# Key transposes of the second sequence behind the next pair's latent, with phase 1's lists reordered

## The chip, the cores and the metric

One core of a Trainium2 chip runs the whole program. The metric is the device time of one execution in us; lower is better. The engines are named as in the profile: TensorE is PE, VectorE is DVE, ScalarE is ACT, GpSimd is POOL, and SyncE, which issues nearly all DMAs here, is SP.

## The reference

32 sequences of 128 tokens, 1024 wide, in float32. Each is normalised, scaled and shifted by a projection of its condition, projected to queries, and through a latent of 256 to the keys and values of 4 heads; queries and keys are rotated; 16 heads attend; the result is projected and added to x.

```python
proj = t_emb @ W_ada.T + b_ada
h = (x - mu) * jax.lax.rsqrt(var + LN_EPS)
h = h * (1.0 + scale[:, None, :]) + shift[:, None, :]
q = (h @ Wq.T)...
c_kv = h @ Wkd.T
k = (c_kv @ Wku.T)...
v = (c_kv @ Wvu.T)...
q = q * cos + _rotate_half(q) * sin
k = k * cos + _rotate_half(k) * sin
attn = jax.nn.softmax(scores, axis=-1)
out = y.transpose(0, 2, 1, 3).reshape(B, T, C) @ Wo.T
return x + out
```

The sequences are short enough (128 tokens) that the mask hides nothing.

## The kernel before, in words

**Numbers.** Every product runs in three passes of a 4-byte type: high part times high part, high times low, low times high (`passes`, whose matmuls are issued at L937; transposes are issued at L929). So each left operand is split into a high part, which ACT copies, and a low part, which POOL or DVE subtracts. h is split into a_hi and a_lo (`h_high` on ACT, `h_low` on POOL). The query projection is done for a pair of sequences by seven half-size block products instead of eight (A11_B11, A12_B21, S1_T1, S2_T2, S4_B22, S3_T3, A22_T4); their sums of blocks of h are made by POOL (`make_sum`) and split by ACT (`s_high`) and DVE (`s_low`).

**Stages.** A set-up loads the weights, projects the condition with W_ada in eight blocks (`load_ada`, `project`, `turn`, `scale_and_shift`) and splits the weights. Phase 1 goes over 16 pairs of sequences (p0 to p15): the latent, the seven products, keys and values (`kv`), the rope, and the split of both. It stores queries to q_dram, keys and values with their low parts to kv_dram, and, beside that, prepares the output weights in units (`load_chunk`, `unit_sum`, `unit_high`, `unit_low`, `store_unit`). Phase 2 is the attention over the same pairs, with the output projection.

**Order.** Every engine has a list of calls written out by hand: a start for p0 and p1, a `pair_step` that a loop of the engine repeats, a passage from p15 into the attention (r0 to r2 are its first pairs), and an `attention_step`. Engines run their lists strictly in order and wait on semaphores that count finished steps; a late step holds all that stands behind it on that engine. SP's list is the order in which the transfers enter its queue.

**The steps around the change.** For each sequence s of a pair, `kv` writes keys and values to one bank. `v_high` (ACT, L1428) copies the values into the tile kvout; it waits until the store of the sequence before has left kvout (kv_stored), because there is only one kvout. `k_multiply` (DVE, L1840) waits for v_high, `k_add` for k_multiply (L1850 writes k_rope). `k_transposes` (PE, L985) waits for k_add and for `kt_low` of the sequence before. `kt_high` (ACT) and `kt_low` (DVE, L1819) write the transposed keys into kvout, and `store_kv` (SP, L404) sends kvout to kv_dram, 768 KB. In the loop before, k_transposes of the second sequence is the last call of PE's `pair_step` (L1166).

`load_x` (L381) brings a sequence's x for the statistics (`statistics`, `aggregate` on DVE, `deviation` on ACT, which also stores the two numbers of each token to stat_dram); `load_stat` brings them back, spread over the partitions; `load_xt` brings the transposed x, which POOL normalises in place (`normalize`, two instructions, L677 for all of POOL's arithmetic) and ACT scales into h (`modulate`). `add_snapshot` (DVE, L1853) adds two products and waits for the second of them; `q_multiply` and `q_add` rotate the queries. `zero` (POOL, L750) clears kvout once. `pick` copies a sequence's scale and shift.

```python
def k_transposes(s):
    pe.wait_ge(k_roped, s.count(1, 1))
    wait(pe, kt_split, s.count(1, 0))
    transposes(ps_tr, ...).then_inc(kt_done, 1)
def v_high(s):
    act.wait_ge(kv_done, s.count(1, 1))
    wait(act, kv_stored, s.count(16, 0))
```

Of the kernel before, what the change touches and what calls it, by code (L numbers as in the profile page):

```python
# [29 lines left out]
HALF = KD // 2  # L30
# [6 lines left out]
A11_B11, A12_B21, S1_T1, S2_T2, S4_B22, S3_T3, A22_T4 = range(7)  # L37
# [94 lines left out]
def build(nc, x, x_t, cond_t, w_ada_t, b_ada, wq_t, wkd_t, wkv_t, wo_t, cos_q, sin_q, cos_k, sin_k,  # L132
          stat_dram, q_dram, kv_dram, wo_dram, out):
    ctx = ExitStack()
    with ctx:
# [243 lines left out]
        def _(sp):  # L379
# [138 lines left out]
            p0, p1, p2, p3, p4, p5 = Pair(0, 0), Pair(0, 1), Pair(1, 0), Pair(1, 1), Pair(2, 0), Pair(2, 1)  # L518
# [24 lines left out]
            load_x(p2.seq(0))  # L543
            load_stat(p1.seq(0))
            load_xt(p1.seq(0), 0)
            load_chunk(p0)
            load_xt(p1.seq(0), 1)
            store_unit(p0, 1)
            load_x(p2.seq(1))
            load_stat(p1.seq(1))  # L550
            store_q(p0, 0)
            load_xt(p1.seq(1), 0)
            store_unit(p0, 2)
            load_x(p3.seq(0))
            load_xt(p1.seq(1), 1)
            store_kv(p0.seq(0))
            store_q(p0, 1)
            store_unit(p0, 3)
            load_x(p3.seq(1))
            load_xt(p2.seq(0), 0)  # L560
            load_stat(p2.seq(0))
            store_q(p0, 2)
            load_xt(p2.seq(0), 1)
            store_q(p0, 3)
            load_x(p4.seq(0))
            store_unit(p1, 0)
            store_kv(p0.seq(1))
            load_stat(p2.seq(1))
            load_xt(p2.seq(1), 0)
            load_x(p4.seq(1))  # L570
            store_unit(p1, 1)
            load_xt(p2.seq(1), 1)
            store_kv(p1.seq(0))
            store_q(p1, 0)
            load_x(p5.seq(0))
            store_unit(p1, 2)
            store_q(p1, 1)
            load_xt(p3.seq(0), 0)
            load_xt(p3.seq(0), 1)
# [35 lines left out]
            load_q(r0.seq(0))  # L615
            load_chunk(p15)
            store_unit(p14, 3)
            load_wo(A11_B11)
            store_kv(p15.seq(0))
            store_unit(p15, 0)  # L620
            load_kt(r0.seq(0))
            store_q(p14, 3)
            load_wo(A12_B21)
            store_q(p15, 0)
            load_v(r0.seq(0))
            store_unit(p15, 1)
            load_kt(r0.seq(1))
            load_q(r0.seq(1))
            load_wo(S1_T1)
            store_unit(p15, 2)  # L630
            store_kv(p15.seq(1))
            store_q(p15, 1)
            load_q(r1.seq(0))
            load_v(r0.seq(1))
            load_kt(r1.seq(0))
            load_wo(S2_T2)
# [3 lines left out]
            load_wo(S4_B22)  # L640
# [3 lines left out]
            load_residual(r0)  # L644
            load_q(r2.seq(0))
            load_kt(r2.seq(0))
# [28 lines left out]
        def _(pool):  # L675
# [117 lines left out]
            h_low(p0.seq(1), 0)  # L793
            pick(p1.seq(0))
            pick(p1.seq(1))
# [7 lines left out]
            zero()  # L803
            normalize(p1.seq(0), 1)
            h_low(p1.seq(0), 0)
            normalize(p1.seq(1), 0)
            h_low(p1.seq(0), 1)
            normalize(p1.seq(1), 1)
            h_low(p1.seq(1), 0)
            unit_sum(p1, 0)  # L810
            pick(p2.seq(0))
            h_low(p1.seq(1), 1)
            make_sum(p1, 0)
            make_sum(p1, 1)
            make_sum(p1, 2)
            make_sum(p1, 3)
            unit_sum(p1, 1)
            normalize(p2.seq(0), 0)
            normalize(p2.seq(0), 1)
            unit_sum(p1, 2)  # L820
            pick(p2.seq(1))
            h_low(p2.seq(0), 0)
            pick(p3.seq(0))
            normalize(p2.seq(1), 0)
            h_low(p2.seq(0), 1)
            normalize(p2.seq(1), 1)
            h_low(p2.seq(1), 0)
            unit_sum(p1, 3)

            def pair_step(p):  # L830
                ahead, far = p.moved(1), p.moved(2)
                h_low(p.seq(1), 1)
                make_sum(p, 0)
                make_sum(p, 1)
# [14 lines left out]
                h_low(ahead.seq(1), 0)  # L849

# [7 lines left out]
            p15 = Pair(7, 1)  # L858
# [4 lines left out]
            make_sum(p15, 2)  # L863
            unit_sum(p15, 0)
            make_sum(p15, 3)
            unit_sum(p15, 1)
            unit_sum(p15, 2)
            unit_sum(p15, 3)
            normalize_probs(r0.seq(0), 0)
            normalize_probs(r0.seq(0), 1)  # L870
            normalize_probs(r0.seq(0), 2)
# [1477 lines left out]
```

## Time and profile before

| what | value |
|---|---|
| runs before the change | 1119.75 us median of 3 (1119.59 to 1124.05) |
| the profiled execution | 1117.24 us, of which the span of the profile is 1115.4 us |
| mean granted clock of TensorE | 0.983 of full speed |
| PE busy | 1040.4 us, 93% of the span |
| DVE, ACT, POOL busy | 73%, 69%, 68% |
| DMA | 203.86 MB, 183 GB/s in the mean |

Views used: the page's head gives the busy time of each engine. The list of waits says for which releaser an engine stood idle, in total. The timeline lists instructions by start; square brackets hold the idle time ahead of one and what ended it. The chain of waits follows the work that ended last backwards, step by step. The windows give each engine's busy time in a stretch, the granted clock of TensorE (1.00 is 2.4 GHz, 0.50 is 1.2 GHz) and the busy share of the DMA engines with their GB/s. Matmuls overlap in the pipeline, so one's cost is taken from start to start. Set-up: about 0 to 58 us; phase 1: to about 560 us; attention: to the end.

### The profile page before, as it was taken

The page shows a single profiled execution, that of the slowest core. Times are in us where ns is not written, and L with a number is a line of the kernel's source. Part 1 is how long each engine was busy: PE and PEld are TensorE (multiplying, and loading weights), DVE is VectorE, ACT ScalarE, POOL GpSimd, SP SyncE. Part 2 cuts the span into 40 slices and gives each one's busy share as a digit, 9 for nine tenths or more (in the row PEclk, how much of TensorE's full clock was granted, in tenths as well). Part 3 has the DMA queues.
Part 4 walks back from the last instruction along what each step waited for, and adds up shares of the span by engine and source line. Part 5 has one row for each costly group of instructions (what it writes and reads, how often), then busy time and mean ns, then how long its engine had stood idle before and what let it go on. Part 6 is the DMA issues. An engine that isn't in the chain of part 4 may idle for free.

```text
span 1115.4 us, 20446 instructions
## 1 busy us (share of the span) xinstructions
PE 1040.4 (93%) x5664; PEld 867.7 (78%) x5664; DVE 812.0 (73%) x1374; ACT 765.9 (69%) x2266; POOL 754.9 (68%) x632
## 2 busy tenths in 40 slices
PE   4598999989998989999989999999999999999997
PEld 2277877778787777788768888888888888888876
DVE  2788988787888777787697666776666766666762
ACT  3676766666666556665498877778778778777771
POOL 0598878677877677797246766566765567665664
PEclk9789999999999999999999999999999999999999
DMA  9948766567665665655996434423434335344321
GB/s 339 334 118 211 236 197 201 168 190 226 207 197 165 201 169 170 199 186 193 321 388 275 171 133 171 139 99 139 161 140 169 98 110 169 133 168 151 124 85 57
DMA packets 86084, 203.86 MB, mean 183 GB/s; under 512 B 12816, under 2 KB 31376, under 8 KB 83600
## 3 DMA queue, kind: packets, MB, share of 16 engines
q1 hardware_dynamic: 80704, 203.06, 54.7%
q10 hardware_dynamic: 5328, 0.17, 0.3%
q8 instruction: 24, 0.39, 0.2%
q14 instruction: 28, 0.23, 0.1%
HBM read 129.77 MB, written 73.43 MB: 182 GB/s over the span
## 4 chain that ended last, share of the span: by engine, by line
PE 64%; DMA 15%; DVE 7%; ACT 5%; issue 4%; POOL 3%; SPq 2%; DVEq 0%; ACTq 0%; POOLq 0%
PE bank L937 51%; DMA kv_dram<-kvout 8%; PE bank L929 7%; PE bank L1096 3%; PE bank L1097 3%; DMA ada1b<-w_ada_t 2%; DMA cut_raw<-wo_t 2%; DMA stat_dram<-mv 1%; POOL xt L677 1%; ACT probs L1505 1%; ACT h L1360 1%; DVE bank L1837 1%; DMA xin<-x_in 1%; DVE kvout L1783 1%; DVE cut_out L1783 1%
## 5 line engine op out<-in xcount | busy, mean ns | idle before, releaser
L937 PE MATMUL bank<-w_hi,a_hi 128*128 128x512 f32 x896 | 360.8, 403 | 17.0 <-POOL a_lo L677 13.1
L937 PE MATMUL bank<-w_hi,a_lo 128*128 128x512 f32 x896 | 352.1, 393 | 0.0
L937 PE MATMUL bank<-w_lo,a_hi 128*128 128x512 f32 x896 | 351.5, 392 | 0.0
L937 PEld LDWEIGHTS bank<-w_hi,a_hi 128*128 128x128 f32 x896 | 169.0, 189 | 56.2 <-POOL a_lo L677 14.7
L677 POOL TENSOR_TENSOR xt<-xt,stat 128x512 f32<-128x512 f32 x124 | 187.2, 1518 | 33.6 <-DMA xt<-x_t 28.8
L937 PEld LDWEIGHTS bank<-w_hi,a_lo 128*128 128x128 f32 x896 | 168.6, 188 | 37.1
L677 POOL TENSOR_TENSOR probs<-probs,rsum 128x512 f32<-128x512 f32 x128 | 132.6, 1041 | 95.5 <-DVE rsum L1947 95.3
L937 PEld LDWEIGHTS bank<-w_lo,a_hi 128*128 128x128 f32 x896 | 169.2, 189 | 30.2
L1505 ACT ACTIVATE probs<-bank,negmax 128x128 f32<-128x128 f32 x512 | 180.9, 373 | 8.0 <-DVE negmax L1941 7.4
L677 POOL TENSOR_TENSOR a_lo<-y,a_hi 128x512 fp32r<-128x512 f32 x96 | 123.9, 1291 | 84.4 <-ACT a_hi L1327 84.4
L1965 DVE TENSOR_TENSOR y<-bank,y_corr 64x512 f32<-64x512 f32 x128 | 86.8, 678 | 65.4 <-ACT y_corr L1327 64.7
L1941 DVE TENSOR_REDUCE negmax<-bank 128x4 f32<-128x512 f32 x128 | 87.7, 685 | 63.4 <-PE bank L937 62.9
L677 POOL TENSOR_TENSOR a_lo<-h,a_hi 128x512 fp32r<-128x512 f32 x64 | 89.2, 1402 | 58.9 <-ACT a_hi L1327 58.9
L1327 ACT ACTIVATE y_corr<-bank 64x512 f32<-64x512 f32 x128 | 76.3, 596 | 68.9 <-PE bank L1097 66.7
L1360 ACT ACTIVATE h<-xt,mod_now 128x128 f32<-128x128 f32 x240 | 98.8, 483 | 35.6 <-POOL xt L677 29.6
L1505 ACT ACTIVATION_READ_ACCUMULATOR probs<-bank,negmax 128x1 f32 x512 | 108.6, 212 | 0.0
L1327 ACT ACTIVATE a_hi<-h 128x512 fp32r<-128x512 f32 x128 | 79.1, 627 | 37.3 <-POOL h L677 27.4
L937 PE MATMUL bank<-kt_in,qt_hi 128*128 128x256 f32 x512 | 101.1, 290 | 0.5 <-DVE qt_lo L1783 0.3
L1979 DVE TENSOR_TENSOR x_res<-bank,x_res 128x512 f32<-128x512 f32 x112 | 76.3, 682 | 30.5 <-PE bank L937 30.0
L1327 ACT ACTIVATE pt_hi<-bank 128x512 fp32r<-128x512 f32 x128 | 76.3, 596 | 25.4 <-PE bank L929 24.1
L937 PEld LDWEIGHTS bank<-kt_in,qt_hi 128*128 128x128 f32 x512 | 83.9, 189 | 9.0 <-DVE qt_lo L1783 1.0
L1783 DVE TENSOR_TENSOR pt_lo<-bank,pt_hi 128x512 fp32r<-128x512 f32 x128 | 87.4, 683 | 4.3 <-ACT pt_hi L1327 4.3
(101 smaller groups left out, 2095.9 us busy)
## 6 DMA issues: line engine op xcount, KB each, us to landing
kv_dram<-kvout SPq DMA_DIRECT2D x32, 768.0 KB, 6.4
xin<-x_in SPq DMA_DIRECT2D x32, 512.0 KB, 5.3
q_dram<-q_out SPq DMA_DIRECT2D x64, 256.0 KB, 5.5
q_in<-q_dram SPq DMA_DIRECT2D x32, 512.0 KB, 5.1
kt_in<-kv_dram SPq DMA_DIRECT2D x32, 512.0 KB, 3.6
x_res<-x_in SPq DMA_DIRECT2D x16, 1024.0 KB, 7.4
out<-x_res SPq DMA_DIRECT2D x32, 512.0 KB, 6.3
xt<-x_t SPq DMA_DIRECT2D x62, 256.0 KB, 3.4
```

The lines of the kernel that those rows point to most:

```text
L677: return pool.tensor_tensor(dst, a, b, op)
L929: last = pe.transpose(dst[:, j * P:(j + 1) * P], src, ident[:])
L937: last = pe.matmul(acc, a, w, start=(not adds and first and m == 0), stop=(final and m == 2), skip_group_check=adds)
L1096: pe.matmul(ps_y[:], v_in[:, s.a, g, :], pt_hi[:, g % 2, :], start=True, stop=True)
L1097: pe.matmul(ps_y[0:HD, :], v_in[:, s.a, g, 0:HD], pt_lo[:, g % 2, :], start=False, stop=True, skip_group_check=True).then_inc(pv_done, 1)
L1327: return act.activation(dst, src, ACT.Copy)
L1360: last = act.activation(h[:, s.a, c, k, :], src[:, k, :], ACT.Identity, scale=scale, bias=shift)
L1505: last = act.activation(probs[:, u, j, :], ps_s[u % 2][:, j * P:(j + 1) * P], ACT.Exp, bias=negmax[:, u, j:j + 1], accum_out=esum[:, u, j: ...
L1783: return dve.tensor_tensor(dst, a, b, ALU.subtract)
L1941: dve.tensor_reduce(negmax[:, u, :], ps_s[u % 2][:].rearrange("p (j s) -> p j s", j=G), AX_X, ALU.max, negate=True).then_inc(max_ready, 1)
L1965: dve.tensor_tensor(y[s.i // 2][s.a][e * HD:(e + 1) * HD, c, :], ps_y[0:HD, :], y_corr[:], ALU.add).then_inc(y_ready, 1)
L1979: dve.tensor_tensor(dst, acc[:], dst, ALU.add).then_inc(o_summed, 1)
```

## The change

All steps keep their bodies; only the lists change. On PE, k_transposes of a pair's second sequence leaves the end of its own `pair_step` and stands in the next one, behind both halves of the latent and the first quarter of A11_B11; kv and k_transposes of the first sequence stand later among the products. On ACT and DVE, v_high, k_multiply and k_add of the second sequence move into the next pair's step as well. On SP, x is loaded two pairs ahead instead of three to four, and the statistics on DVE and ACT follow. On POOL, the picks are spread and the units interleaved otherwise. The starts, the set-up and the passage into the attention are reordered to suit; attention_step is not changed. The loop bodies, one engine after another:

SP:
```diff
     def pair_step(p):
-        last, ahead, far, farther, farthest = p.moved(-1), p.moved(1), p.moved(2), p.moved(3), p.moved(4)
+        last, ahead, far = p.moved(-1), p.moved(1), p.moved(2)
+        load_x(far.seq(0))
+        load_xt(ahead.seq(0), 1)
         store_unit(last, 3)
-        load_x(farther.seq(1))
         store_kv(last.seq(1))
         store_q(last, 2)
-        store_q(last, 3)
-        load_stat(ahead.seq(1))
         load_chunk(p)
         store_unit(p, 0)
         load_xt(ahead.seq(1), 0)
-        load_stat(far.seq(0))
+        load_stat(ahead.seq(1))
+        store_q(last, 3)
+        load_x(far.seq(1))
         load_xt(ahead.seq(1), 1)
         store_q(p, 0)
-        load_x(farthest.seq(0))
         store_unit(p, 1)
+        store_q(p, 1)
         store_kv(p.seq(0))
+        load_stat(far.seq(0))
+        store_unit(p, 2)
         load_xt(far.seq(0), 0)
-        store_q(p, 1)
-        store_unit(p, 2)
-        load_xt(far.seq(0), 1)
```

POOL:
```diff
     def pair_step(p):
         ahead, far = p.moved(1), p.moved(2)
         h_low(p.seq(1), 1)
         make_sum(p, 0)
+        pick(ahead.seq(1))
         make_sum(p, 1)
         make_sum(p, 2)
         make_sum(p, 3)
@5 +835,14 @@
         normalize(ahead.seq(0), 0)
         normalize(ahead.seq(0), 1)
         unit_sum(p, 1)
+        h_low(ahead.seq(0), 0)
         unit_sum(p, 2)
         unit_sum(p, 3)
-        pick(ahead.seq(1))
-        pick(far.seq(0))
-        h_low(ahead.seq(0), 0)
         normalize(ahead.seq(1), 0)
         normalize(ahead.seq(1), 1)
         h_low(ahead.seq(0), 1)
         h_low(ahead.seq(1), 0)
+        pick(far.seq(0))
```

PE:
```diff
     def pair_step(p):
+        last = p.moved(-1)
         latent(p, 0)
         latent(p, 1)
-        q_part(p, A11_B11, range(HALF))
+        q_part(p, A11_B11, [0])
+        k_transposes(last.seq(1))
+        q_part(p, A11_B11, range(1, 4))
         q_part(p, A12_B21, range(HALF))
-        q_part(p, S1_T1, range(0, 2))
+        q_part(p, S1_T1, range(HALF))
+        q_part(p, S2_T2, range(0, 2))
         kv(p.seq(0))
-        q_part(p, S1_T1, range(2, 4))
-        q_part(p, S2_T2, range(0, 2))
-        k_transposes(p.seq(0))
         q_part(p, S2_T2, range(2, 4))
         q_part(p, S4_B22, range(HALF))
-        q_part(p, S3_T3, range(HALF))
+        q_part(p, S3_T3, range(0, 2))
+        k_transposes(p.seq(0))
+        q_part(p, S3_T3, range(2, 4))
         kv(p.seq(1))
         q_part(p, A22_T4, range(HALF))
-        k_transposes(p.seq(1))
```

ACT:
```diff
     def pair_step(p):
-        last, ahead, far, farther = p.moved(-1), p.moved(1), p.moved(2), p.moved(3)
-        kt_high(last.seq(1))
-        deviation(far.seq(1))
+        last, ahead, far = p.moved(-1), p.moved(1), p.moved(2)
+        h_high(p.seq(1), 1)
+        v_high(last.seq(1))
         unit_high(last, 3)
         s_high(p, 0)
+        deviation(ahead.seq(1))
+        kt_high(last.seq(1))
         s_high(p, 1)
         ckvt_high(p)
         s_high(p, 2)
         snapshot(p, 0)
         unit_high(p, 0)
         modulate(ahead.seq(0), 0)
-        v_high(p.seq(0))
+        s_high(p, 3)
         h_high(ahead.seq(0), 0)
         modulate(ahead.seq(0), 1)
         snapshot(p, 1)
         unit_high(p, 1)
+        snapshot(p, 2)
+        v_high(p.seq(0))
+        h_high(ahead.seq(0), 1)
+        deviation(far.seq(0))
         kt_high(p.seq(0))
-        h_high(ahead.seq(0), 1)
-        s_high(p, 3)
-        snapshot(p, 2)
-        deviation(farther.seq(0))
         modulate(ahead.seq(1), 0)
+        unit_high(p, 2)
         h_high(ahead.seq(1), 0)
-        unit_high(p, 2)
-        v_high(p.seq(1))
         modulate(ahead.seq(1), 1)
-        h_high(ahead.seq(1), 1)
```

DVE:
```diff
     def pair_step(p):
-        last, farther = p.moved(-1), p.moved(3)
+        last, ahead, far = p.moved(-1), p.moved(1), p.moved(2)
+        statistics(ahead.seq(1), 1)
+        aggregate(ahead.seq(1))
         q_add(last, 2)
-        statistics(farther.seq(0), 0)
+        q_multiply(last, 3)
+        k_multiply(last.seq(1))
+        k_add(last.seq(1))
+        unit_low(last, 3)
         v_low(last.seq(1))
-        statistics(farther.seq(0), 1)
-        q_multiply(last, 3)
-        unit_low(last, 3)
-        kt_low(last.seq(1))
         q_add(last, 3)
         s_low(p, 0)
+        statistics(far.seq(0), 0)
+        kt_low(last.seq(1))
         s_low(p, 1)
+        statistics(far.seq(0), 1)
+        unit_low(p, 0)
+        s_low(p, 2)
+        add_snapshot(p, 0)
         ckvt_low(p)
-        s_low(p, 2)
-        unit_low(p, 0)
-        add_snapshot(p, 0)
-        aggregate(farther.seq(0))
-        statistics(farther.seq(1), 0)
         q_multiply(p, 0)
+        aggregate(far.seq(0))
+        q_add(p, 0)
+        s_low(p, 3)
+        unit_low(p, 1)
         k_multiply(p.seq(0))
+        v_low(p.seq(0))
         k_add(p.seq(0))
-        statistics(farther.seq(1), 1)
-        q_add(p, 0)
-        v_low(p.seq(0))
-        unit_low(p, 1)
-        kt_low(p.seq(0))
-        s_low(p, 3)
         add_snapshot(p, 1)
         q_multiply(p, 1)
         q_add(p, 1)
         add_snapshot(p, 2)
+        kt_low(p.seq(0))
         unit_low(p, 2)
-        k_multiply(p.seq(1))
-        aggregate(farther.seq(1))
-        k_add(p.seq(1))
+        statistics(far.seq(1), 0)
         q_multiply(p, 2)
```

The head of SP's list for the set-up:
```diff
+    load_x(p0.seq(0))
     load_ada(0)
     load_cond()
-    load_x(p0.seq(0))
     load_ada(1)
     load_ada(2)
-    load_ada(3)
     load_raw("kd", raw_kd, wkd_t)
     load_x(p0.seq(1))
+    load_ada(3)
     load_raw("11", raw11, wq_t[0])
-    load_raw("21", raw21, wq_t[2])
     load_stat(p0.seq(0))
     load_xt(p0.seq(0), 0)
-    load_xt(p0.seq(0), 1)
+    load_raw("12", raw12, wq_t[1])
+    load_raw("22", raw22, wq_t[3])
+    load_raw("21", raw21, wq_t[2])
     load_x(p1.seq(0))
     load_raw("kv", raw_kv, wkv_t)
-    load_raw("12", raw12, wq_t[1])
-    load_raw("22", raw22, wq_t[3])
+    load_xt(p0.seq(0), 1)
     load_ada(4)
-    load_ada(5)
     load_stat(p0.seq(1))
     load_xt1()
-    load_x(p1.seq(1))
+    load_ada(5)
     load_ada(6)
     load_ada(7)
+    load_x(p1.seq(1))
     load_x(p2.seq(0))
+    load_chunk(p0)
```

Of the other lists, the places that matter: POOL's `zero()` goes from between the two `normalize(p1.seq(0), ...)` to the place behind `h_low(p0.seq(1), 0)`, ahead of one `pick` (the other moves behind `normalize(p1.seq(0), 1)`). ACT starts with `deviation(p0.seq(0))` and then `ada_copy(0)`. DVE makes the four weight sums ahead of `weight_low(A12_B21)`. In PE's passage, `k_transposes(p14.seq(1))` stands between the halves of p15's latent, and those of p15's second sequence in the middle of S4_B22 where they stood in S3_T3:
```diff
             latent(p15, 0)
+            q_part(p15, A11_B11, range(0, 2))
+            k_transposes(p14.seq(1))
             latent(p15, 1)
...
-            q_part(p15, S4_B22, range(HALF))
-            q_part(p15, S3_T3, [0])
+            q_part(p15, S4_B22, range(0, 2))
             k_transposes(p15.seq(1))
```

## Rows read from the trace of the kernel before

**Rows 1.** Head of the page: span, then busy us of each engine (share) xinstructions.
```profile
span 1115.4 us, 20446 instructions
...
PE 1040.4 (93%) x5664; PEld 867.7 (78%) x5664; DVE 812.0 (73%) x1374; ACT 765.9 (69%) x2266; POOL 754.9 (68%) x632
```

**Rows 2.** PE's waits up to 560 us: line <- releaser: us, times, longest.
```profile
PE bank L929 <- DVE k_rope L1850: 26.2, 12, 3.7
```

**Rows 3.** PE's timeline: start, us, line op [idle before <-releaser]; starts of k_transposes.
```profile
150.26 0.44 PE L929 MATMUL bank<-ident,k_rope 128*128 128x128 f32 x2 [1.52 <-DVE k_rope L1850]
...
340.01 0.44 PE L929 MATMUL bank<-ident,k_rope 128*128 128x128 f32 x2 [2.98 <-DVE k_rope L1850]
...
485.34 0.38 PE L929 MATMUL bank<-ident,k_rope 128*128 128x128 f32 x2
...
513.72 0.38 PE L929 MATMUL bank<-ident,k_rope 128*128 128x128 f32 x2
...
524.94 0.38 PE L929 MATMUL bank<-ident,k_rope 128*128 128x128 f32 x2
```

**Rows 4.** The same timeline, single matmuls of one pair.
```profile
345.34 0.28 PE L937 MATMUL bank<-a_hi,wkd_hi 128*128 128x256 f32 x1
...
347.34 0.28 PE L937 MATMUL bank<-a_hi,wkd_lo 128*128 128x256 f32 x1
...
349.29 0.39 PE L937 MATMUL bank<-w_hi,a_lo 128*128 128x512 f32 x1
...
354.05 0.39 PE L937 MATMUL bank<-w_hi,a_lo 128*128 128x512 f32 x1
```

**Rows 5.** Windows, behind the wait at 340 us: busy of engines, granted clock, DMA.
```profile
340.00:346.00 6.00, 5.99 (x38) 6.00 (x39) 5.95 (x11) 4.11 (x12) 4.72 (x4) 0.72 0.13 44
```

**Rows 6.** The chain of waits from 320 to 380 us: start, us, what.
```profile
328.52 9.77 DMA kv_dram<-kvout
...
340.45 15.40 PE bank L937 x84
...
361.30 9.39 DMA kv_dram<-kvout
```

**Rows 7.** SP's queue, timeline from 325 us: start, us, DMA issued.
```profile
327.03 0.33 SPq L383 DMA_DIRECT2D xin<-x_in  x1
327.67 0.41 SPq L435 DMA_DIRECT2D wo_dram<-cut_out  x1
```

**Rows 8.** The tile kvout from 110 to 115 us: its one store.
```profile
DMA to landing us min/median/max: 3.4/3.4/3.4
```

**Rows 9.** The tile stat from 181 to 438 us: its loads.
```profile
DMA to landing us min/median/max: 3.0/4.5/6.6
```

**Rows 10.** Groups by line and shape, 181 to 438 us: xcount | busy us, mean ns | idle before.
```profile
L677 POOL TENSOR_TENSOR xt<-xt,stat 128x512 f32<-128x512 f32 x64 | 95.9, 1508 | 2.5
...
L677 POOL TENSOR_TENSOR a_lo<-h,a_hi 128x512 fp32r<-128x512 f32 x32 | 42.7, 1344 | 37.1 <-ACT a_hi L1327 37.1
L1783 DVE TENSOR_TENSOR a_lo<-h,a_hi 128x512 fp32r<-128x512 f32 x32 | 42.5, 1347 | 0.5 <-ACT a_hi L1327 0.3
...
L677 POOL TENSOR_TENSOR h<-h 128x512 f32<-128x512 f32 x32 | 41.9, 1308 | 2.5
...
L677 POOL TENSOR_TENSOR cut_raw<-cut_raw 128x256 f32<-128x256 f32 x16 | 13.6, 852 | 0.9
```

**Rows 11.** Windows of two odd pairs, with a wait and without; columns as in rows 5.
```profile
406.00:438.00 32.00, 29.84 (x148) 25.45 (x148) 25.48 (x42) 19.50 (x50) 25.94 (x22) 0.95 0.63 189
468.50:497.00 28.50, 28.48 (x152) 24.12 (x150) 23.25 (x36) 18.75 (x45) 26.07 (x22) 1.00 0.50 173
```

**Rows 12.** The chain of waits from 30 to 60 us.
```profile
44.22 9.79 DMA ada1b<-w_ada_t
```

**Rows 13.** Windows of the set-up; columns as in rows 5.
```profile
0.00:28.00 28.00, 11.76 (x80) 6.11 (x80) 8.48 (x13) 10.05 (x20) 1.00 (x10) 1.00 0.95 340
```

**Rows 14.** POOL's timeline from 72 us.
```profile
74.54 1.39 POOL L752 MEMSET kvout<- 128x1536 f32 x1
```

More of the change, by code:

```diff
@@ L550, in _ @@
[L550 to L556, printed above, removed]
+            load_stat(p1.seq(1))
+            load_xt(p1.seq(1), 0)
+            load_xt(p1.seq(1), 1)
+            store_q(p0, 0)
+            store_unit(p0, 2)
+            load_x(p2.seq(1))
             store_q(p0, 1)
             store_unit(p0, 3)
-            load_x(p3.seq(1))
@@ L793, in _ @@
             h_low(p0.seq(1), 0)
+            zero()
             pick(p1.seq(0))
-            pick(p1.seq(1))
             h_low(p0.seq(0), 1)
@@ L1569, in _ @@
             h_high(p0.seq(1), 1)
+            snapshot(p0, 0)
             deviation(p1.seq(1))
-            snapshot(p0, 0)
+            s_high(p0, 0)
             unit_high(p0, 1)
-            s_high(p0, 0)
+            weight_high(S3_T3)
+            s_high(p0, 1)
+            ckvt_high(p0)
+            s_high(p0, 2)
+            snapshot(p0, 1)
+            s_high(p0, 3)
+            modulate(p1.seq(0), 0)
+            v_high(p0.seq(0))
+            h_high(p1.seq(0), 0)
+            modulate(p1.seq(0), 1)
@@ L1660, in _ @@
             r0, r1, r2 = Pair(0, 0), Pair(0, 1), Pair(1, 0)
+            h_high(p15.seq(1), 1)
+            v_high(p14.seq(1))
             kt_high(p14.seq(1))
@@ L2015, in _ @@
             statistics(p2.seq(0), 1)
+            add_snapshot(p0, 0)
+            s_low(p0, 0)
+            unit_low(p0, 1)
+            q_multiply(p0, 0)
+            s_low(p0, 1)
+            ckvt_low(p0)
+            s_low(p0, 2)
+            s_low(p0, 3)
             weight_low(S3_T3)
-            unit_low(p0, 1)
-            s_low(p0, 0)
-            add_snapshot(p0, 0)
-            q_multiply(p0, 0)
+            q_add(p0, 0)
+            unit_low(p0, 2)
+            v_low(p0.seq(0))
             aggregate(p2.seq(0))
-            s_low(p0, 1)
@@ L2023, in _ @@
-            s_low(p0, 2)
-            q_add(p0, 0)
-            ckvt_low(p0)
-            statistics(p2.seq(1), 0)
-            statistics(p2.seq(1), 1)
-            unit_low(p0, 2)
-            s_low(p0, 3)
             k_multiply(p0.seq(0))
-            k_add(p0.seq(0))
-            aggregate(p2.seq(1))
             weight_low(A22_T4)
             add_snapshot(p0, 1)
-            v_low(p0.seq(0))
-            kt_low(p0.seq(0))
             add_snapshot(p0, 2)
+            k_add(p0.seq(0))
             q_multiply(p0, 1)
@@ L2039, in _ @@
             q_add(p0, 1)
+            statistics(p2.seq(1), 0)
             unit_low(p0, 3)
+            q_multiply(p0, 2)
+            kt_low(p0.seq(0))
+            q_add(p0, 2)
+            statistics(p2.seq(1), 1)
+            aggregate(p2.seq(1))
+            q_multiply(p0, 3)
+            s_low(p1, 0)
+            q_add(p0, 3)
+            unit_low(p1, 0)
+            s_low(p1, 1)
             statistics(p3.seq(0), 0)
-            statistics(p3.seq(0), 1)
-            aggregate(p3.seq(0))
@@ L2060, in _ @@
+            kt_low(p0.seq(1))
             add_snapshot(p1, 0)
-            statistics(p4.seq(0), 0)
-            statistics(p4.seq(0), 1)
+            statistics(p3.seq(0), 1)
+            unit_low(p1, 1)
             q_multiply(p1, 0)
-            unit_low(p1, 1)
+            s_low(p1, 3)
+            aggregate(p3.seq(0))
+            q_add(p1, 0)
             k_multiply(p1.seq(0))
+            v_low(p1.seq(0))
             k_add(p1.seq(0))
-            aggregate(p4.seq(0))
-            v_low(p1.seq(0))
@@ L2069, in _ @@
-            s_low(p1, 3)
-            kt_low(p1.seq(0))
-            q_add(p1, 0)
-            statistics(p4.seq(1), 0)
             add_snapshot(p1, 1)
-            statistics(p4.seq(1), 1)
             q_multiply(p1, 1)
             add_snapshot(p1, 2)
+            q_add(p1, 1)
             unit_low(p1, 2)
-            q_add(p1, 1)
-            k_multiply(p1.seq(1))
-            k_add(p1.seq(1))
+            kt_low(p1.seq(0))
             q_multiply(p1, 2)
-            aggregate(p4.seq(1))
+            statistics(p3.seq(1), 0)
@@ L2130, in _ @@
             q_add(p14, 2)
+            q_multiply(p14, 3)
+            k_multiply(p14.seq(1))
+            k_add(p14.seq(1))
             v_low(p14.seq(1))
+            q_add(p14, 3)
             kt_low(p14.seq(1))
-            q_multiply(p14, 3)
             unit_low(p14, 3)
```

376 lines of the change are left out of this document (177 added, 199 removed).

## The prediction

> **What bounds the kernel now.** The head of the page shows TensorE (PE) busy for 93% of a span of 1115.4 us [rows 1], so the question is only where the other 7% lies. The list of PE's waits gives the answer by line: 26.2 us in 12 waits end at an add into k_rope [rows 2], more than any other releaser. These are the transposes of a sequence's keys. The timeline of PE shows which ones: k_transposes of a pair's second sequence, the last thing in `pair_step`. From 150.26 to 524.94 us twelve pairs pass [rows 3], 374.7 us or 31.2 us each. The wait-free pair between the first-sequence starts 485.34 and 513.72 takes 28.4 us [rows 3]. From single matmuls: 48 of the latent at 2.00/17 = 0.118 us (first and last of 18), 84 of the products and 12 of the keys and values at 4.76/21 = 0.227 us (first and last of 22) [rows 4], and four transposes of some 0.15 us make 5.6 + 21.8 + 0.6 = 28.0 us. I take 28.2 us as the floor of a pair: the twelve pairs hold 374.7 - 12 x 28.2 = 36 us above it.
>
> The waits alone are not 36 us. In the 6 us behind one of them the granted clock averages 0.72 [rows 5]; full speed is the 2.4 GHz level, and a part at 1.2 GHz costs 6 x 0.28 = 1.7 us. It stands behind a wait of 2.98 us (340.01, [rows 3]). Six of the eight waits over 2 us are followed by such a stretch, 10 us together; those under 2 us, like the 1.52 us at 150.26 [rows 3], by none.
>
> Why do the keys come late? The chain of waits between 320 and 380 us is a closed ring of 32 us [rows 6]: the store of kvout lands after 9.77 us, v_high may then overwrite kvout, the rope follows, the transposes, 15.4 us of PE up to the first sequence's kv, its rope, kt_low, and the next store (9.39 us). PE is inside this ring. The store is slow because of its place in SP's queue: load_x and store_unit were issued 1.5 and 0.85 us ahead of it [rows 7]. A store of the same 768 KB with nothing large ahead lands in 3.4 us [rows 8].
>
> **The change, part by part.** I count the new order in us from the start of a pair's latent, at 0.118 and 0.227 us a matmul. Latent to 5.6, a quarter of A11 to 6.3, the moved transposes of the last pair's second sequence to 6.6, A11 to 8.6, A12 to 11.4, S1 to 14.1, half of S2 to 15.4, kv to 16.8, S2 to 18.2, S4 to 20.9, half of S3 to 22.3, the first sequence's transposes to 22.6, S3 to 24.0, second kv to 25.4, A22 to 28.1. The same work, so nothing is added on PE; the k_rope now has 2.7 + 5.6 + 0.7 = 9.0 us of PE work between its kv and its transposes, where it had 2.7.
>
> *The ring.* In the new lists kt_low of the first sequence stands behind add_snapshot 2, which needs S3 (24.0): add to 25.0, kt_low to 25.9, store issued at 26.2. On SP only store_q (256 KB, about 24.1) is near; load_x of both sequences has moved to the head of the pair and to behind store_q(last, 3). So this store should land nearer to the 3.4 us of [rows 8] than to the 9.77 of [rows 6]; I take 5. It lands at 31.2, 3.1 in the next pair; v_high to 3.5, k_multiply and k_add to 5.0 (DVE reaches them at 3.4 in any case, after statistics, q_add and q_multiply), transposes wanted at 6.3. Slack 1.3 us: the wait is gone. The store may take 6.3 us before PE waits.
>
> *What is queued behind.* On ACT, v_high(last) now stands behind h_high(p.seq(1), 1) and no longer ahead of it, so a late store holds neither the second half of the latent nor GpSimd's (POOL's) make_sum. It does hold s_high(p, 0) and deviation. On DVE, k_multiply(last) holds s_low 0 to 2 and ckvt_low: s_low 0 ends at 7.9 (S1 wants it at 11.4), ckvt_low at 14.5 (kv wants it at 15.4). On SP, store_kv(last) waits for kt_low at 9.4; store_q(last, 2) behind it lands about 16, so q_multiply(p, 0), ready at 14.5, may wait 1.5 us. The first sequence's k_add then ends at 21.8 against 22.3 wanted, which PE covers.
>
> *Statistics.* They run one to two pairs ahead instead of three. deviation(ahead.seq(1)) issues its store near 7, load_stat waits behind load_xt(ahead.seq(1), 0) until 13.6 and lands 3.0 to 6.6 us later, 4.5 in the median [rows 9], at 18.1. POOL wants it at 17.0 (even pairs) or 18.6 (odd). From there POOL has two normalize, two h_low and a pick, 9 us, and the next latent needs them at 28.1: slack about 1.
>
> *POOL and DVE.* An odd pair has 8 instructions of normalize at 1.51, 4 h_low at 1.34, 4 sums at 1.31 us [rows 10] and four unit_sum at 0.85, 26 us in all, 25.9 by the view of the stretch [rows 11]; it can start only once A22 has freed h_high's slot, about 1.0 us in. 26.9 of 28.2 us: almost full. DVE holds 25.5 us of the pair [rows 11] and waits for products of PE at three places. What speaks for this fitting is the odd pair from 468.5 to 497, with 26.07 us of POOL inside 28.5 us and PE busy throughout [rows 11]; what speaks against it is that DVE held only 23.25 us there, the statistics being over. With several slacks of 0.3 to 1.3 us I take 0.5 us of waits left in each pair: 28.7 us.
>
> The Trainium skill says (SBUF — State Buffer, Who interferes with whom) that a DVE instruction with two SBUF inputs and a GpSimd one that reads SBUF exclude each other for a whole instruction, a rule that speaks against packing the two closer. By it the four s_low would add to POOL, 31 us in odd pairs and 28 in even ones, and the sum would be some 1099 us instead of 1082. The odd pair of 28.5 us just shown doesn't bear that out in full; spans of both engines may hold blocked time already.
>
> *Set-up and first pairs.* The chain shows the last W_ada block landing 9.79 us after its issue, at 54.0 [rows 12]. Of what stood ahead of it, one x block of 512 KB moves behind it (1.5 us at the 340 GB/s of the set-up, [rows 13]) and the block is issued near its old time; I take -2 us, bounds -4 and +1. zero(), 1.39 us [rows 14], stood among normalize of pair 1 on a POOL without gaps; it is now ahead of the first h_low(.., 1), where two picks stood: -1.4 us. The wait of 1.52 us at the end of pair 1 [rows 3] goes with the others: -1.5.
>
> *Into the attention.* Pair 15's kv store now stands behind load_wo of 2 MB as before, while its last transposes move 2 us earlier; no wait was there, one of up to 2 us may come. The stage then fills with weight loads, so I take 0 with -2 to +2. The attention loop is untouched: 0.
>
> **Sum**, against the profiled execution's own 1117.24 us (span 1115.4 and 1.8 around it; the median of the runs shown is 2.5 higher): 12 x (28.7 - 31.2) = -30; -1.5; -1.4; -2; together -34.9, so **1082 us**. At the floor of 28.2, with the better set-up and end, it is 1117 - 36 - 1.5 - 1.4 - 4 - 2 = 1072; at 29.6 a pair and -4 for the rest, 1117 - 19 - 4 = 1094.
>
> **Rivals.** *The feeding engines become the bound.* Once PE's wait is gone, POOL and DVE have no pause left, and waits on a_lo or on add_snapshot come in place of k_rope: worked out as POOL and the four s_low of DVE (1.35 us each, [rows 10]) one after another: 25.9 + 5.4 = 31.3 us in odd pairs, PE's 28.2 in even ones, 29.8 on average, 30 with some of POOL's late start; 12 x (30 - 31.2) = -14 and -4 make 1099. For it: POOL's 26.9 of 28.2, and DVE's s_low of 1.35 us beside POOL; against it: the 28.5 us pair. This is also what the skill's rule on the shared port would do. Chance 0.20 (1094 to 1105).
>
> *The ring stays shut.* Were the store still at 9.4 us, landing to landing is 0.4 + 1.2 + 0.5 + 17.3 of PE to S3's end + 0.3 + 0.7 + 0.9 + 0.4 + 9.4 = 31.1, and 32.8 with a slow-clock stretch: no gain in the pairs, 1110 to 1120, the transposes only waiting elsewhere. Against it: SP's new order and the 3.4 us row. Chance 0.08.
>
> *Slower: the statistics come too late.* Place: normalize(ahead.seq(1), 0) on POOL. Each us by which load_stat lands after 18.6 lengthens the pair. It decides from a landing at about 22.7, where a pair takes 31.7; at 24, 33: 12 x 1.8 - 6 makes 1133. It needs 6 us more than the median of [rows 9] with its 6.6 us maximum, or ACT's deviation held up by v_high. Chance 0.05.
>
> **How the numbers follow.** Forecast (1072 to 1094) 0.67, feeding engines 0.20, ring 0.08, statistics 0.05. The range of 8 in 10 runs from 1070 (2 us under the floor's sum, for the set-up's unknown) up into the second case, to 1102. About 0.5%, 5.6 us, is what a measurement of this kernel can tell from no change. Faster by more: the first two cases and a little of the third, 0.89; within: 0.05; slower: 0.06.
>
> **What would show it.** Right: no wait on k_rope over 1 us in the pair loop, granted clock 1.0 from the first pair on, pairs of 28 to 29 us, first sequence's stores landing in 4 to 6 us. Wrong: v_high ended by kv_dram stores with PE idle behind it (ring), PE waits on POOL's a_lo at the latent (feeding engines), POOL idle until stat (statistics).

## The result and the profile after

The changed kernel takes 1088.18 us in the median of 4 runs (1085.59 to 1089.14), against 1121.9 us (1119.59 to 1126.29) for the kernel before beside it: a ratio of 0.9688, 95% interval 0.9663 to 0.9713. The profiled execution takes 1085.59 us with a span of 1083.8 us, 31.6 us less than the span of [rows 1]. Line numbers of the changed kernel differ by a few: L933 issues the matmuls of the passes, L925 transposes, L1853 is k_add.

Head of the page after, to be read beside [rows 1]:

```profile
span 1083.8 us, 20386 instructions
...
PE 1029.5 (95%) x5664; PEld 862.6 (80%) x5664; DVE 794.0 (73%) x1374; ACT 762.9 (70%) x2266; POOL 752.9 (69%) x632
```

The work on PE is the same 5664 matmuls; what went is idle time and time at the slow clock. PE's waits of the kernel after from 150 to 500 us (line <- releaser: us, times, longest), the stretch in which most of the waits of [rows 2] lay, are one single wait:

```profile
PE bank L933 <- POOL a_lo L673: 1.2, 1, 1.2
```

The list of its waits from 56 to 150 us holds the only wait on k_rope that is left:

```profile
PE bank L933 <- issue: 2.8, 1, 2.8
PE bank L925 <- DVE k_rope L1853: 2.3, 1, 2.3
```

The tile kvout of the kernel after, 150 to 500 us, both sequences' stores together, beside the 9.77 and 9.39 us of [rows 6], which are stores of first sequences (those now take 3.3 to 4.7 us; the 5.6 is a second sequence's):

```profile
DMA to landing us min/median/max: 3.3/4.0/5.6
```

PE's timeline shows where the pairs stand: the first matmul of p3's latent and of p15's. Before, these came at 150.46 and 525.08 us, each 0.1 to 0.2 us behind the transposes of [rows 3].

```profile
148.79 0.37 PE L933 MATMUL bank<-a_hi,wkd_hi 128*128 128x256 f32 x1
...
487.43 0.28 PE L933 MATMUL bank<-a_hi,wkd_hi 128*128 128x256 f32 x1
```

Twelve pairs now take 338.64 us, 28.22 each; they took 374.62. Two windows of 28 us (p11, an odd pair, then p12; columns as in [rows 5]) show PE busy for all of it at full clock, and how closely POOL and DVE are filled beside it:

```profile
376.00:404.00 28.00, 28.00 (x150) 23.90 (x149) 25.79 (x44) 19.60 (x51) 25.49 (x22) 1.00 0.67 215
404.00:432.00 28.00, 28.00 (x150) 23.95 (x149) 22.34 (x42) 19.37 (x50) 22.13 (x18) 1.00 0.72 226
```

The pairs gain 36.0 us, more than the whole kernel does. From p15's latent to the end of the span it was 1115.4 - 525.08 = 590.3 us and is 1083.8 - 487.43 = 596.4 us: 6.1 us are given back in the passage into the attention. PE's waits of the kernel after between 480 and 640 us begin with one that the kernel before does not have:

```profile
PE bank L925 <- DMA q_in<-q_dram: 2.9, 1, 2.9
PE bank L1092 <- DVE y L1968: 2.1, 3, 1.5
```

The chain of waits there (start, us, what) names it. SP stands for the last store of cut_out, for which the residual's load waits in both kernels; then its order has load_wo(S4_B22), two transfers of weights, and load_kt ahead of load_q(r2.seq(0)). That load takes 11.67 us and PE stands for it:

```profile
538.25 10.55 DMA wo_dram<-cut_out
...
551.04 11.67 DMA q_in<-q_dram
562.71 0.04 issue
562.76 1.12 PE bank L925 x4
```

The windows of the stretch: in the 7 us around the end of the wait (562.76) PE is busy for 6.24 us at a mean granted clock of 0.53, so 6.24 x 0.47 = 2.9 us are lost, while the DMA engines are full (share 1.02).

```profile
556.00:562.00 6.00, 3.82 (x26) 3.02 (x24) 4.13 (x7) 4.07 (x9) 5.96 (x6) 0.98 1.02 411
562.00:569.00 7.00, 6.24 (x22) 5.28 (x23) 2.48 (x4) 2.51 (x10) 0.89 (x1) 0.53 1.02 418
```

In the kernel before SP issues the same load straight behind x's residual; load_wo(S4_B22) went out earlier, and the weights of S3_T3 and A22_T4 follow q (SP's queue, start, us, DMA issued):

```profile
587.15 0.38 SPq L508 DMA_DIRECT2D x_res<-x_in  x1
587.64 0.40 SPq L472 DMA_DIRECT2D q_in<-q_dram  x1
588.14 0.41 SPq L487 DMA_DIRECT2D kt_in<-kv_dram  x1
588.65 0.52 SPq L459 DMA_DIRECT2D w_hi<-wo_dram  x1
```

### The profile page after: what moved, and what is told of

The parts are those of the page before. It is cut to its first block, busy times and chain, and to the rows that moved or that the text cites. A ratio compares the mean times of both kernels' runs of the same rounds, so it can differ in the third digit from the quotient of the medians.

```text
span 1083.8 us, 20386 instructions
## 1 busy us (share of the span) xinstructions
PE 1029.5 (95%) x5664; PEld 862.6 (80%) x5664; DVE 794.0 (73%) x1374; ACT 762.9 (70%) x2266; POOL 752.9 (69%) x632
## 4 chain that ended last, share of the span: by engine, by line
PE 82%; DMA 7%; POOL 4%; DVE 3%; issue 2%; ACT 1%; SPq 1%; POOLq 0%; DVEq 0%; ACTq 0%
PE bank L933 69%; PE bank L925 8%; PE bank L1093 2%; PE bank L1092 2%; DMA xin<-x_in 2%; DMA ada0b<-w_ada_t 2%; POOL xt L673 2%; DMA q_in<-q_dram 1%; POOL a_lo L673 1%; DMA wo_dram<-cut_out 1%; POOL h L673 1%; DMA stat_dram<-mv 1%; SPq L441 0%; DMA stat<-stat_dram 0%; ACT probs L1510 0%
## 5 line engine op out<-in xcount | busy, mean ns | idle before, releaser
L933 PE MATMUL bank<-w_hi,a_hi 128*128 128x512 f32 x896 | 362.3, 404 | 17.6 <-POOL a_lo L673 13.6
L933 PE MATMUL bank<-w_hi,a_lo 128*128 128x512 f32 x896 | 353.1, 394 | 0.0
L933 PE MATMUL bank<-w_lo,a_hi 128*128 128x512 f32 x896 | 352.7, 394 | 0.0
L673 POOL TENSOR_TENSOR xt<-xt,stat 128x512 f32<-128x512 f32 x124 | 182.0, 1476 | 49.7 <-DMA xt<-x_t 27.7
L933 PEld LDWEIGHTS bank<-w_hi,a_hi 128*128 128x128 f32 x896 | 169.9, 190 | 53.1 <-POOL a_lo L673 15.6
L933 PEld LDWEIGHTS bank<-w_hi,a_lo 128*128 128x128 f32 x896 | 169.3, 189 | 37.3
L933 PEld LDWEIGHTS bank<-w_lo,a_hi 128*128 128x128 f32 x896 | 170.0, 190 | 30.0
L933 PE MATMUL bank<-kt_in,qt_hi 128*128 128x256 f32 x512 | 101.1, 290 | 0.7 <-ACT probs L1510 0.7
L933 PEld LDWEIGHTS bank<-kt_in,qt_hi 128*128 128x128 f32 x512 | 83.9, 189 | 9.5 <-issue 1.1
```

The lines of the kernel that those rows point to most:

```text
L673: return pool.tensor_tensor(dst, a, b, op)
L933: last = pe.matmul(acc, a, w, start=(not adds and first and m == 0), stop=(final and m == 2), skip_group_check=adds)
```

## The experiments

The chips of the experiments ran the kernel before in 1110 to 1112 us, so kernels are compared by their ratio to it on the same chip. One table for all, from PE's timelines and the spans, one profiled execution each: the mean pair from p2's latent to p15's (13 pairs), and the rest of the span from p15's latent on. Line numbers shift by a few from kernel to kernel; the names of the tiles do not.

| kernel | ratio to before (95%) | us per pair | rest, us |
|---|---|---|---|
| before | 1 | 31.18 | 590.3 |
| after | 0.9688 (0.9663 to 0.9713) | 28.22 | 596.4 |
| after, run again | 0.9739 (0.9711 to 0.9766) | 28.14 | 596.2 |
| e1, transposes moved, alone | 1.0471 (1.0426 to 1.0515) | 34.92 | 595.4 |
| e2, one load moved, alone | 0.9728 (0.9688 to 0.9769) | 28.61 | 590.3 |
| e3, after, transposes put back | 1.0484 (1.0434 to 1.0534) | 34.09 | 594.4 |
| e4, after, 512 KB ahead of the store | 0.9913 (0.987 to 0.9956) | 29.50 | 598.4 |
| e11, after, 512 KB behind the store | 0.9854 (0.9804 to 0.9905) | 29.32 | 595.8 |
| e5, after, 1 MB ahead of the store | 1.0037 (1.0014 to 1.0059) | 30.65 | 599.9 |
| e9, e1 and its followers | 0.9958 (0.9928 to 0.9987) | 30.13 | 595.4 |
| e10, e9 and e2 | 0.9893 (0.9855 to 0.9931) | 29.47 | 593.9 |
| e6, after, passage mended | 0.9703 (0.9679 to 0.9726) | 28.12 | 593.0 |
| e7, after, start mended | 0.9734 (0.9712 to 0.9756) | 28.07 | 595.7 |
| e8, e6 and e7 | 0.969 (0.9666 to 0.9713) | 28.06 | 592.9 |

**e1: the move of the title alone.** The kernel before, with the second sequence's transposes behind the next latent and nothing else changed (the starts and the passage to suit):

```diff
-                q_part(p, A11_B11, range(HALF))
+                q_part(p, A11_B11, [0])
+                k_transposes(last.seq(1))
+                q_part(p, A11_B11, range(1, 4))
...
-                k_transposes(p.seq(1))
```

> The kernel before with one edit: k_transposes of the second sequence goes behind the next pair's latent and a quarter of A11 (in the passage of p15 directly behind its latent). All other lists, SP's slow store among them, stay. Ring theory: the wait is a closed ring of store, v_high, rope, transposes, PE up to kv, rope, kt_low, store; PE's share of it falls from 15.4 us (13.7 at full clock) to 2.0 + 2.7 + 1.4 + 1.4 = 7.5, so the ring takes 1.7 + 7.5 + 5.4 + 9.4 = 24 us, less than the 28.2 of PE's work: pairs of 28.2 to 29.5, 1084 to 1098 us. Rival, the slow store alone decides: stores stay at 9 us, the wait only moves behind the latent, 1110 to 1122.

Measured: 1164.48 us (1160.97 to 1169.6) beside 1111.69, slower by 4.7%. Neither text had this. Waits of the other engines from 150 to 480 us:

```profile
DVE cut_out L1785 <- ACT cut_out L1329: 61.6, 16, 7.9
ACT kvout L1329 <- PE bank L929: 57.5, 14, 7.9
ACT kvout L1329 <- DMA kv_dram<-kvout: 36.7, 18, 3.8
```

and of PE in the same stretch:

```profile
PE bank L937 <- DVE a_lo L1785: 21.7, 11, 2.6
PE bank L929 <- DVE k_rope L1852: 13.8, 9, 2.6
```

ACT's list still begins a pair with kt_high(last.seq(1)), which needs the transposes; now it stands there up to 7.9 us, and deviation, unit_high and s_high(p, 0) behind it stand too. The waits on k_rope are about halved (25.3 us over the same stretch of before) and come back, larger, as waits on the split sums.

**e2: one line of SP's list alone.** The kernel before, where the load of x two places ahead of the first sequence's store is issued right behind it instead:

```diff
                 store_q(p, 0)
-                load_x(farthest.seq(0))
                 store_unit(p, 1)
                 store_kv(p.seq(0))
+                load_x(farthest.seq(0))
```

> The kernel before with one edit in SP's loop: the load_x that stood two places ahead of the first sequence's store_kv goes right behind it. Ring theory: the store lands in about 6 us instead of 9.4, the ring falls from 32.4 to 32.4 - 3.4 - 1.7 (no slow clock) = 27.3 us, under PE's 28.2, and the wait is gone without any move of the transposes: pairs of 28.2 to 29.5, 1084 to 1098 us. Rival, the place of the transposes decides: 1112 to 1122. Second rival, x comes late and the statistics hold DVE: 1100 to 1125, with DVE idle on xin at the start of the pairs.

Measured: 1081.63 us (1079.07 to 1082.43) beside 1111.69, 0.9728, a little under its text's 1084 to 1098. SP's queue, where [rows 7] had load_x ahead:

```profile
336.48 0.41 SPq L435 DMA_DIRECT2D wo_dram<-cut_out  x1
337.42 0.33 SPq L407 DMA_DIRECT2D kv_dram<-kvout  x1
338.02 0.35 SPq L383 DMA_DIRECT2D xin<-x_in  x1
```

The tile kvout, 150 to 480 us (the kernel before has 3.3/6.5/10.5 there):

```profile
DMA to landing us min/median/max: 3.3/4.7/6.5
```

PE's waits in the same stretch:

```profile
PE bank L929 <- DVE k_rope L1850: 1.8, 2, 1.1
PE bank L937 <- DVE a_lo L1783: 1.2, 2, 0.6
```

ACT, which stood 33.7 us for kv_dram in the kernel before, has no such wait at all. The ring of [rows 6] opens with this one line, and no transposes have moved. The interval covers that of the whole change run again, though the pairs themselves stay 0.4 to 0.5 us longer than there (28.61 against 28.22 and 28.14). The kernel before shows the same in its last pairs, where no x is left to load: the store issued at 427.32 us, 1.43 us behind a load_x, lands in 9.3 us, the one at 459.42, with store_unit still ahead of it but no load_x, in 3.3.

**e3: the changed lists without the move.** The kernel after, with k_transposes back at the end of its own pair (e1's diff read backwards, on PE alone).

> The changed kernel with k_transposes of the second sequence back at the end of its own pair; v_high, k_multiply and k_add stay in the next pair's lists, SP's order too. Ring theory with the order of the lists: k_add comes some 5 us into the next pair, so PE waits 4 to 5 us at the end of each pair, 33 us a pair, 35 with a stretch at the 1.2 GHz level: 1140 to 1170 us. Rival, the fast store alone makes the gain: 1085 to 1095.

Measured: 1166.66 us, 1.0484. PE's waits from 150 to 480 us:

```profile
PE bank L925 <- DVE k_rope L1851: 39.4, 10, 4.1
```

The tile kvout in that stretch:

```profile
DMA to landing us min/median/max: 3.3/3.5/3.8
```

This is the time that was expected. The stores land in under 4 us, and yet the pair is nearly as long as in e1: in the new lists k_multiply and k_add of the second sequence belong to the next pair, so PE at the end of its own pair must wait for them. The move is needed by the lists around it.

**e9 and e10: the move with its followers, without and with e2.** On e1, ACT's kt_high(last.seq(1)) goes behind ckvt_high and DVE's kt_low(last.seq(1)) behind s_low(p, 0); e10 adds e2's line.

```diff
-                kt_high(last.seq(1))
                 deviation(far.seq(1))
...
                 ckvt_high(p)
+                kt_high(last.seq(1))
...
-                kt_low(last.seq(1))
                 q_add(last, 3)
                 s_low(p, 0)
+                kt_low(last.seq(1))
```

> The kernel before with the moved k_transposes and, beside it, what must follow it: kt_high behind ckvt_high on ACT, kt_low behind s_low 0 on DVE. The slow store stays. Theory: the 5 to 8 us in which ACT stood at kt_high made the run with PE's list alone slower; with that gone the ring of 24 us fits under 28.2: 1075 to 1095 us on this chip (before: 1110). Rival, the slow store still decides, wherever the transposes stand: 1100 to 1125. Second rival, blocked queues are not the cause: again 1150 to 1170.

> The run with k_transposes, kt_high and kt_low moved, and load_x behind the first sequence's store as well. If both ways open the ring, and PE's 28.2 us is the floor, they don't add: the same as load_x moved alone within 6 us (0.973 of the kernel before). If the store alone decides, the same too; if the moved transposes cost something of their own, slower than load_x moved alone by more than 6 us.

Measured: e9 1105.67 us, e10 1098.34 us, both beside 1111.79. e9 takes away e1's blockade, and what is left stays near the kernel before, as the first rival had it, with the slow store in place (up to 9.4 us, ACT 16.5 us in 8 waits for it). e10 has the store at 3.2 to 4.3 us, and is still above e2, which leaves the transposes where they were; PE's waits in it, 150 to 480 us:

```profile
PE bank L937 <- DVE a_lo L1785: 6.7, 5, 1.6
PE bank L929 <- DVE k_rope L1852: 3.0, 5, 0.6
```

So in the old lists the move costs something of its own even with its two nearest followers (29.47 against 28.61 us per pair). It was not tried with more of them.

**e5, e4 and e11: how much the store may lose.** The kernel after, with copies of 512 KB from x to a spare tensor in SP's queue beside the first sequence's store: two ahead of it (e5), one ahead (e4), one right behind (e11). The computation is the same but for the spare copies.

```diff
                 store_q(p, 1)
+                for part in range(1):
+                    sp.dma_start(spare[part * P:(part + 1) * P, :], x[bass.ds(p.seq(part).index * T, T), :]).then_inc(spare_done, 16)
                 store_kv(p.seq(0))
                 load_stat(far.seq(0))
                 store_unit(p, 2)
```

> The changed kernel with two copies of 512 KB each, of x to a spare place in DRAM, issued right ahead of the first sequence's store_kv in SP's loop; nothing waits for them. Ring theory: the store lands in 9 us or more instead of 3.3 to 4.7; the moved transposes can bear 6.3, so 3 us of wait come back, 31 to 33 us a pair with the slow clock: 1115 to 1145 us. Rival, with the transposes moved the store is in no ring that matters: 1085 to 1095.

> The changed kernel with one copy of 512 KB from x to a spare place in DRAM ahead of the first sequence's store_kv. Two such copies gave 30.4 us a pair. Ring theory with the 6.3 us that the prediction gave the store: it lands in about 6, so hardly any wait returns: 28.2 to 28.7 us a pair, 0 to 7 us more than the changed kernel. Rival, no slack is left and every us of the store counts: half of what two copies cost, some 17 us more.

> The kernel after, with the same 512 KB copy as in the run with one copy ahead, but issued right behind the store of kvout instead of right ahead of it; everything behind the two in SP's queue (the loads of the two numbers per token, the store of the output weights) meets the copy as before. If the store's own landing carried that run's loss, the store is back at 4 to 6 us here, few waits of ACT on kv_dram are left, and the time is 0.974 to 0.980 of the kernel before. Rival: the copy did its harm through the transfers behind it (stat loads, the store of cut_out), whichever side of the kv store it stands on: then the loss stays, 0.986 to 0.993, with POOL waiting 20 us or more for stat and PE for ckvt_lo.

Measured: e5 1116.01 us, e4 1101.67 us, e11 1095.0 us, beside 1111.69, 1111.79 and 1110.62. The first two looked like a store without any slack: the time climbs by 0.017 and 0.030 as the longest landing goes to 6.7 and 8.1 us. e4 came out as its second text had it; e11 was made to ask whether for that reason. Its kvout, 150 to 480 us:

```profile
DMA to landing us min/median/max: 3.3/3.6/5.5
```

and its waits there, PE's and others':

```profile
ACT cut_out L1336 <- DMA wo_dram<-cut_out: 51.4, 16, 4.3
...
POOL xt L677 <- DMA stat<-stat_dram: 22.7, 10, 3.5
...
PE bank L937 <- DVE ckvt_lo L1790: 8.2, 5, 2.0
ACT kvout L1336 <- DMA kv_dram<-kvout: 6.8, 9, 2.5
```

The same views of e4:

```profile
ACT kvout L1336 <- DMA kv_dram<-kvout: 32.7, 12, 3.6
ACT cut_out L1336 <- DMA wo_dram<-cut_out: 29.4, 14, 3.3
POOL xt L677 <- DMA stat<-stat_dram: 26.1, 10, 4.4
...
PE bank L937 <- DVE ckvt_lo L1790: 8.5, 10, 2.0
```

With the store of kvout fast again, PE waits 8.2 us for ckvt_lo as in e4, and the pair stays at 29.32 us. What has grown beside the kernel after run again is ACT's wait for the store of cut_out behind the copy (51.4 against 33.5 us) and POOL's for the stat loads (22.7 against 5.9 us). Of the loss of e4 (0.9913 - 0.9739 = 0.017) e11 keeps 0.9854 - 0.9739 = 0.012, between its two texts' bounds but nearer the rival's; the intervals of e4 and e11 overlap, so how much of the loss is the store's own stays open, as does the split between cut_out and stat. That a copy costs time in the new lists on either side of the store is shown; that it does so through kvout alone is not.

**e6, e7, e8: mending what was given back.** e6 puts load_q ahead of the weights in the passage; e7 mends the two steps of the start that held PE in the kernel after: ACT's snapshot(p0, 2), which S3_T3 waits for, goes ahead of modulate(p1.seq(0), 1), which waits for POOL; and DVE's statistics(p3.seq(0), 0), which waits for a load of 9.61 us, goes behind the steps that p0's second keys need. e8 does both.

```diff
             load_residual(r0)
+            load_q(r2.seq(0))
             load_wo(S4_B22)
             load_kt(r2.seq(0))
-            load_q(r2.seq(0))
```

```diff
+            snapshot(p0, 2)
...
-            snapshot(p0, 2)
...
-            statistics(p3.seq(0), 0)
...
+            statistics(p3.seq(0), 0)
```

> The changed kernel with one edit in SP's passage: load_q of r2's first sequence goes ahead of load_wo(S4_B22), which the change had put in front of it. Theory: the 2.9 us wait of PE on q_in at 562.8 us and the stretch at the 1.2 GHz level around it (3 us more) are the 5.7 us that the passage gave back; 4 to 6 us less than the changed kernel. Rival, the weight of S4_B22 is then late by as much, or q_in lands no earlier behind the residual: within 1.5 us of the changed kernel.

> The changed kernel with two edits in the starts: ACT's snapshot(p0, 2) ahead of modulate(p1.seq(0), 1), on which it stood waiting for POOL, and DVE's statistics(p3.seq(0), 0), which waits 9.6 us for x, behind k_multiply and kt_low of p0's second sequence. Theory: the waits of 2.75 us at 80.6 (with 1.7 us of slow clock) and 2.3 us at 105.0 go: 3 to 6 us less than the changed kernel. Rival, POOL's normalize and h_low set the start of pair 1 in any case: within 1.5 us.

> Both sets of edits together: if both theories hold, 7 to 12 us less than the changed kernel, 1076 to 1081 us; if only that of the passage holds, 1081 to 1085.

Measured beside 1110.16 us: e6 1077.8 us, e7 1080.71, e8 1075.76 (1074.79 to 1077.89), the kernel after 1081.27 (1078.46 to 1086.24). e6 takes 3.2 us from the rest of the span (593.0 against 596.2) and 3.5 us from the time, a little under its 4 to 6. Its runs overlap those of the kernel after, but the rest does not: 595.7 to 596.4 us in the three kernels without the edit, 593.0 and 592.9 in the two with it. PE still waits for q_in there, 1.9 us in 2 waits. e7 cannot be told from no edit: in place of the waits it mends PE waits at the start for a multiply of the rope on DVE (2.2 us, also in e8). e8 is the fastest of the four on this chip and under both bounds of its text; none of its runs overlaps one of the kernel after. Its interval overlaps that of e6, so nothing is shown of the start. The windows of its passage, where the kernel after showed 0.53:

```profile
556.00:562.00 6.00, 6.00 (x41) 5.26 (x40) 5.52 (x10) 5.57 (x17) 4.93 (x5) 1.00 1.02 419
562.00:569.00 7.00, 7.00 (x41) 5.87 (x40) 5.91 (x12) 5.76 (x23) 3.30 (x3) 1.00 1.01 417
```

## Why the prediction came near, and where it was wrong

The sum was -34.9 us; the profiled executions differ by 31.6. It came out near because terms that missed cancel: -30 (pairs), -4.9 (start) and 0 (passage) were -36.0, -1.7 and +6.1. That 6 us too little in one place meet 9 us too much in two others is luck.

- **What bounds the kernel before: right.** The closed ring of [rows 6] is shown by e2: opening it at the store alone gives 0.9728.
- **The pairs: right in mechanism, too small.** The floor of 28.2 us was read from [rows 3, 4], and the pairs reached it (28.22, and 28.06 in e8). The 0.5 us per pair for "slacks of 0.3 to 1.3 us" did not appear on PE, 6 us in all. The 9.0 us of PE work that the moved transposes put between a sequence's kv and its transposes was reckoned beside the faster store, without asking what either does alone. That was the gap: e2 shows that the store's place in SP's queue takes the wait away with the old 2.7 us, and e1 that the move without the lists around it costs 4.7%.
- **The store: better than taken.** First sequences' stores land in 3.3 to 4.7 us, most under 4, where 5 was taken. "The store may take 6.3 us before PE waits" counted only the path through kvout to the transposes. For them it fits: e4, with these stores at 5.1 to 6.7 us from 150 to 480 us, has no wait of PE on k_rope, and e5, with 7.1 to 8.1 us, has 7.4 us in 9 such waits of at most 1.4. But PE waits sooner, for ckvt_lo, which the prediction had only 0.9 us ahead of its need (14.5 against 15.4): 8.5 us in 10 waits in e4, and 8.2 us even in e11, where these stores never take longer than 5.5 us.
- **The start: -4.9 forecast, -1.7 measured.** p0's latent came 2.0 us earlier as reckoned (58.34 to 56.34). From there to p2's latent it was 61.4 us and is 64.3, where zero() was to give 1.4: in its new place it stands ahead of the h_low(.., 1) for which PE then waits 1.31 us at 62.37, and two longer waits follow. One of 2.75 us ends at 80.59, with a granted clock of 0.72 from 80 to 86, so the sign of a full clock from the first pair on did not come. The other is the 2.3 us wait shown above: the chain shows DVE's statistics standing for a load ahead of the k_rope of p0's second keys (9.61 us from 93.48). The wait of 1.52 us ends p2, not p1, by the marks used here; p2 gave 2.5 us (30.69 to 28.18). The same kernel run again gives 147.03 for p3, -3.4, so some 1.8 us of the miss lie within what one kernel varies by.
- **The passage: the step that failed.** "The stage then fills with weight loads, so I take 0 with -2 to +2": it was +6.1, outside its bounds, and +5.9 in the second run. The prediction named p15's transposes as what could be late and missed that the new list issues the weights ahead of q, on DMA engines that are full there. e6 takes back 3.2 us with one line. The cause of the other 2.7 us against the kernel before stays open; they lie in p15 and the first attention pairs, as the last 503 us of both spans agree within 0.4 us.
- **The rivals.** *Ring:* not in the change; e5 delays the store and has ACT standing 52.0 us for it, though by e11 such copies do harm in other ways too. *Statistics:* POOL did wait for stat, 14.2 us in 8 waits of at most 3.1 us between 150 and 500 us, and PE's one wait of 1.2 us was all that came of it. *Feeding engines:* did not come, by that one wait. The Trainium skill's rule on the shared port (SBUF — State Buffer, Who interferes with whom) gave 1099 us by the prediction's sum, and the sum is out, but the rule is not refuted by that. From 181 to 438 us of the kernel after (shortest/median/longest, ns) DVE's subtraction of one shape always takes 0.68 us where one input lies in PSUM, to which PE writes (ckvt_lo), and 0.68 to 1.80 us where both lie in SBUF (s_low):

```profile
L1786 DVE TENSOR_TENSOR a_lo<-h,a_hi x37: 681/1030/1799, 184.4 to 437.5; 128x512 fp32r<-128x512 f32 x37
...
L1786 DVE TENSOR_TENSOR ckvt_lo<-bank,ckvt_hi x9: 681/681/682, 190.8 to 415.6; 128x512 fp32r<-128x512 f32 x9
```

The two s_low that start while POOL is idle (308.19 and 365.04 us) take 0.68, the one of 1.79 in the window of p11 (387.33) lies wholly beside POOL's work. So the span of an s_low holds up to 1.1 us of waiting for POOL, as the prediction allowed it might, and its sum, which added 1.35 us for each to POOL's whole time, counted that as work. At 0.68 us each the window of p11 comes to 25.49 + 4 x 0.68 = 28.2 us in 28.0 us of unbroken PE. Whether two such instructions exclude each other for their whole length stays open.

## What to carry to other kernels

Where one buffer's store releases the next writer, look at what is issued just ahead of that store: one load moved behind it took as much off this kernel's time, within the intervals, as a rewrite of all lists. A step moved in an in-order queue needs everything that waits for it to be moved behind it on the other queues too, or it stops work that never depended on it (1.0471 in e1, 0.9958 with two followers moved in e9). And when a stage is sped up, walk through the next one in its new order, transfer by transfer: this kernel gave 6 us back in a stage that was costed at nothing.

## What the runs showed of the hardware that was not expected

A wait of the same length did not cost the same clock. Behind the wait of 2.98 us 6 x 0.28 = 1.7 us were lost [rows 3, 5], behind the one of 2.94 us in the passage 6.24 x 0.47 = 2.9 us, as much as the wait itself. In e8, with no such wait, the same windows show 1.00. But that "those under 2 us" are followed by no slow stretch holds for the kernel before alone: in e8 the granted clock is 0.50 from 520 to 522 and from 534 to 536 us, behind PE's waits of 1.69 us (to 518.51) and 1.49 us (to 531.40), while the kernel after, with waits of 1.69 and 1.50 us in the same places, has 1.00 behind both.

A copy of 512 KB per pair cost 13 to 19 us over the kernel, while the DMA engines were busy for 0.71 of the pair loop in e11 (0.69 in the kernel after). Ahead of the store or behind it made no difference clear of noise there; that the place in the queue can count with the same traffic is shown by e2.
